# A recommender tower on one core: who empties the turned parts, and when

**Profile.** The page is one execution under the profiler, slowest core; times in us unless marked ns, Lnnn a source line. Parts: engine busy times, 40 slices in busy tenths (PEclk is TensorE's granted clock), DMA queues, the critical chain, the costliest instruction groups (busy, mean ns, idle before and its releaser), DMA issues.

```text
span 113.4 us, 3721 instructions
## 1 busy us (share of the span) xinstructions
PE 101.9 (90%) x1564; PEld 84.9 (75%) x1564; DVE 85.4 (75%) x181; ACT 78.8 (69%) x196; POOL 67.6 (60%) x71
## 2 busy tenths in 40 slices
PE   4988999997998996979599989989979997999992
PEld 4956865875786873759389787976979996997990
DVE  4599999999999999993494883883948869591110
ACT  5179999999999969954462996781937868462111
POOL 2777878877687777777767776777777300000000
PEclk9999999999999999999958999999999999999999
DMA  3899895774858779931221222122222100000000
GB/s 51 238 314 360 301 320 137 267 238 138 263 134 299 208 243 388 377 128 39 62 52 52 66 54 53 46 69 52 52 56 65 49 6 3 6 6 0 0 0 1
DMA packets 6119, 14.72 MB, mean 130 GB/s; under 512 B 1995, under 2 KB 1995, under 8 KB 5974
## 3 DMA queue, kind: packets, MB, share of 16 engines
q1 hardware_dynamic: 4034, 10.27, 28.2%
q0 software_dynamic: 2048, 4.20, 12.7%
q10 hardware_dynamic: 20, 0.02, 0.1%
HBM read 14.48 MB, written 0.00 MB: 128 GB/s over the span
## 4 chain that ended last, share of the span: by engine, by line
DVE 42%; PE 40%; issue 10%; ACT 5%; POOL 1%; DVEq 0%; POOLq 0%
DVE onehot L428 25%; PE mlp_ps L327 12%; PE dots L301 10%; DVE hot_low L435 9%; PE mlp_ps L339 5%; DVE pairs L193 4%; ACT pairs L516 4%; PE turned L285 4%; PE mlp_ps L317 3%; PE mlp_ps L271 3%; DVE vecs L171 2%; PE turned L352 2%; DVE vecs L170 2%; PE mlp_ps L347 1%; ACT h_sb L564 1%
## 5 line engine op out<-in xcount | busy, mean ns | idle before, releaser
L241 POOL DMA_INDIRECT gathered<-table,rows x64 | 66.9, 1045 | 20.8 <-issue 19.2
L428 DVE TENSOR_TENSOR onehot<-mlp_ps,hot_rows_sb 128x1536 fp32r<-128x1536 f32 x20 | 34.2, 1750 | 1.2 <-PE mlp_ps L252 1.2
L516 ACT ACTIVATE pairs<-dots 32x80 f32<-32x80 f32 (+3 forms) x112 | 25.6, 228 | 8.9 <-PE dots L301 7.0
L193 DVE COPY pairs<-dots 32x80 f32<-32x80 f32 (+3 forms) x112 | 25.8, 230 | 7.7 <-PE dots L301 5.4
L271 PE MATMUL mlp_ps<-onehot,hot_high 128*128 128x512 f32 (+1 forms) x88 | 24.5, 404 | 3.3 <-DVE onehot L428 2.7
L271 PEld LDWEIGHTS mlp_ps<-onehot,hot_high 128*128 128x128 f32 x88 | 15.1, 197 | 10.2 <-DVE onehot L428 5.2
L271 PE MATMUL mlp_ps<-onehot,hot_low 128*128 128x512 f32 (+1 forms) x88 | 20.4, 374 | 0.3 <-DVE hot_low L435 0.3
L327 PE MATMUL mlp_ps<-pairs,w1p_sb 128*128 128x128 f32 x160 | 20.2, 275 | 0.0
L327 PEld LDWEIGHTS mlp_ps<-pairs,w1p_sb 128*128 128x128 f32 x160 | 19.0, 192 | 0.0
L271 PEld LDWEIGHTS mlp_ps<-onehot,hot_low 128*128 128x128 f32 x88 | 15.3, 188 | 3.7 <-DVE hot_low L435 0.5
L301 PE MATMUL dots<-vecs 128*32 128x27 f32 x1024 | 13.7, 199 | 2.0 <-DVE vecs L171 0.8
(11 more groups left out here) (34 smaller groups left out, 58.4 us busy)
## 6 DMA issues: line engine op xcount, KB each, us to landing
hot_sb<-hot_table SPq DMA_DIRECT2D x10, 512.0 KB, 4.0
wide_ids<-hot_ids SPq DMA_DIRECT2D x10, 256.0 KB, 4.7
w1p_sb<-w_pairs SPq DMA_DIRECT2D x1, 1280.0 KB, 8.3
gathered<-table,rows POOLq DMA_INDIRECT x64, 4.0
w_sb<-w SPq DMA_DIRECT2D x1, 512.0 KB
dense_sb<-dense_t SPq DMA_DIRECT2D x1, 256.0 KB, 9.7
w1d_sb<-w_dense SPq DMA_DIRECT2D x1, 256.0 KB, 10.4
ids_sb<-ids_and_base SPq DMA_DIRECT2D x1, 36.0 KB, 1.9
```

Of the source, the lines that this page charges most:

```text
L193: copied = copy(dst, cols.rearrange("p g t -> p t g"))
L241: nc.gpsimd.indirect_dma_start(gathered[:, h, c, :], None, table, bass.IndirectOffsetOnAxis(rows[:, h, c:c + 1].bitcast(u32), 0),).then_in ...
L428: nc.vector.tensor_tensor(onehot[:, f % 2, k:k + n, :], ids_ps(f).unsqueeze(1).to_broadcast([P, n, B]), hot_rows_sb[:, k:k + n].unsqueeze( ...
L516: return nc.scalar.activation(dst, src, ACT.Copy)
```

**Starting point.**

- median of 3 runs: 114.56 us (114.41 to 114.81)
- the profiled execution: 115.23 us, of which the span from first to last instruction is 113.4 us
- TensorE busy: 101.9 us (90%), weight loads 84.9 us
- VectorE busy: 85.4 us (75%)
- ScalarE busy: 78.8 us (69%)
- GpSimd busy: 67.6 us (60%)
- mean granted TensorE clock: 0.985 of full speed

**Task.**

```python
e = stack([tbl_f[ids[:, f]] for f in range(26)], axis=1)      # 512 x 26 x 128
T = concatenate([r_dense[:, None, :], e], axis=1)             # 512 x 27 x 128
z = einsum('bnd,bmd->bnm', T, T)[:, iu0, iu1]                 # pairs n < m
h = concatenate([z, r_dense], axis=1)                         # 512 x 479
h = maximum(h @ W_top1 + b_top1, 0)                           # 512
h = maximum(h @ W_top2 + b_top2, 0)                           # 256
y = h @ W_top3                                                # 1
```

**Change tried.** For the parts 0 to 3, those turned during the look-ups, ScalarE now does all of the emptying, with the repeats copied from PSUM as before. From part 4 on (half 2 and later), VectorE empties the even parts without the repeats, and ScalarE makes the repeats from the columns already in `vecs`, just ahead of emptying the odd part; for that it waits for VectorE's part of the same half. TensorE's waits follow the new counts. In the last tile both engines empty the last half's parts after the first four of the seven pieces of products(6) and not after all of them, and VectorE's copy of the third layer's output of tile 1 comes after the rest of the pieces. After the loop TensorE does block 0 of tile 3's first layer ahead of the third layer of tile 2.

```diff
--- before.py
+++ after.py
@@ -162,13 +162,28 @@
         stored = sem("stored")
 
 
+
+        BEHIND = len(TURN_AT)
+
+
+        def out_by_dve(n):
+            return max(0, (n - BEHIND + 1) // 2)
+
+        def out_by_act(n):
+            return n if n <= BEHIND else BEHIND + (n - BEHIND) // 2
+
         def evacuate(copy, n):
             half, k = divmod(n, PARTS)
             src = turned[:, n % 2, 0:PART * P].rearrange("p (f j g) -> p j g f", j=4, g=HALF // 4)
             at = k * 2 * PART
-            if k == 0:
+            if k == 0 and n < BEHIND:
                 copy(vecs[:, half, :, :, V:QUAD].rearrange("p g j f -> p j g f"), src[:, :, :, 0:COPIES])
             return copy(vecs[:, half, :, :, at:at + 2 * PART].rearrange("p g j f -> p j g f"), src)
+
+
+        def repeat(copy, half):
+            return copy(vecs[:, half, :, :, V:QUAD].rearrange("p g j f -> p (g j) f"),
+                        vecs[:, half, :, :, 0:COPIES].rearrange("p g j f -> p (g j) f"))
 
 
         def column(col):
@@ -279,7 +294,9 @@
                 n = half * PARTS + k
                 if n >= 2:
 
-                    pe.wait_ge((vecs_dve, vecs_act)[n % 2], n // 2)
+                    if out_by_dve(n - 1):
+                        pe.wait_ge(vecs_dve, out_by_dve(n - 1))
+                    pe.wait_ge(vecs_act, out_by_act(n - 1))
                 pe.wait_ge(landed[n], 16 * PART)
                 for c in range(PART):
                     last = nc.tensor.transpose(turned[:, n % 2, c * P:(c + 1) * P],
@@ -289,8 +306,9 @@
             def dot_products(h):
 
                 n = (h + 1) * PARTS
-                pe.wait_ge(vecs_dve, (n + 1) // 2)
-                pe.wait_ge(vecs_act, n // 2)
+                if out_by_dve(n):
+                    pe.wait_ge(vecs_dve, out_by_dve(n))
+                pe.wait_ge(vecs_act, out_by_act(n))
                 pe.wait_ge(columns_ready, 1 if h < EARLY else 2)
                 if h >= 2:
                     pe.wait_ge(pairs_dve, h - 1)
@@ -409,8 +427,9 @@
                 first_layer(t - 1, 3)
                 second_layer(t - 1)
             t = TILES - 1
+            first_layer(t, 0)
             third_layer(t - 1)
-            for i in range(N1):
+            for i in range(1, N1):
                 first_layer(t, i)
             second_layer(t)
             third_layer(t)
@@ -478,8 +497,6 @@
             dve.wait_ge(hot_rows_ready, 1)
             for f in range(NH):
                 look_up(f)
-                if f - 1 in TURN_AT:
-                    turned_out(*TURN_AT[f - 1])
             dve.wait_ge(small_in, 48)
             for t in range(TILES):
                 h = PER_TILE * t
@@ -491,11 +508,12 @@
                     continue
                 if 1 < t < TILES - 1:
                     turned_out(h + 1, 0)
-                products(h)
+                products(h, range(0, 4))
+                if t + 1 == TILES:
+                    turned_out(h + 1, 0)
+                products(h, range(4, len(PIECES)))
                 if t >= 2:
                     third_layer(t - 2)
-                if t + 1 == TILES:
-                    turned_out(h + 1, 0)
                 first_layer(t - 1, 0)
                 if t + 1 < TILES:
                     turned_out(h + 2, 0)
@@ -547,8 +565,11 @@
 
             def turned_out(half, k):
                 n = half * PARTS + k
-                if n % 2 == 1:
+                if n % 2 == 1 or n < BEHIND:
                     act.wait_ge(turned_ready, n + 1)
+                    if n >= BEHIND:
+                        act.wait_ge(vecs_dve, out_by_dve(n))
+                        repeat(copy, half)
                     evacuate(copy, n).then_inc(vecs_act, 1)
 
             def products(h, part=range(len(PIECES))):
```

**Effect.** Faster: a run takes 0.9% less time than it did.

The changed kernel takes 113.44 us (median of 14 runs, 112.91 to 113.92) against 114.48 us (14 runs, 114.18 to 115.28): ratio 0.991, 95% interval 0.989 to 0.993, so 1.04 us faster. The forecast was 1.59 faster.

A forecast was written before the change was run, and what follows sets the result against it. VectorE, without a gap, bounds the look-ups; later, products, copies and layers hand over to each other. Terms -1.4 + 0.46 + 0.5 - 0.82 - 0.33 = -1.59 take 114.56 to 112.97 us, say 113.0; range 111.8 to 114.2.

The forecast's parts named there:

- look-ups: Parts 0 to 3: with ScalarE emptying them, the look-ups end earlier and the whole kernel gains 1.4 us.
- repeats, halves 2 to 7: Tiles: ScalarE's repeats delay its block 3 at halves 4 and 6, costing +0.46 and +0.5 us.
- part 14 between pieces, and the order: Last tile: emptying part 14 earlier (-0.82 us) and block 0 ahead of third_layer(2) (-0.33 us).
- Look-ups at their end: VectorE ends at 48.96, ScalarE's last one-hot block at 49.39, low products start at about 49.58, 1.43 us earlier.
- r: Price of one 128x320 repeat on ScalarE, taken as 0.41 us, between 0.34 and 0.71.
- The sign that was named: Trace of the changed kernel: ScalarE's repeat rows near 0.43 us long would show the forecast right.
- Stall and clock, 0: Tile 0: TensorE's 1.45 us stall at 56.90 and the low clock after it move along unchanged, 0 us.
- The gathers cap this nowhere: Last tile: gathers don't limit the part 14 gain, as DMA is quiet from 90.5 and last transposes come about 92.9.
- Part 14: Last tile: emptied after eight of fourteen copies of products(6), it removes TensorE's wait ahead of products(7), -0.82 us.
- first_layer(3, 0): After the loop: block 0 ahead of third_layer(2) covers TensorE's wait there, 0.86 - 0.53, so -0.33 us.
- Its pairs ... are there first: Last first layer: block 0's pairs are ready because ScalarE copies them ahead of its second-layer block; supports -0.33 us.
- Weights late: Rival, end of look-ups: TensorE stands until 51.4 for late weights, total gain only 0.9 us, 113.7; chance 0.10.

The follow-up runs named there:

- after_again: The changed kernel unaltered, measured a second time on another chip: 113.22 us against 114.77 for the kernel before, ratio 0.987.
- before_again: The kernel before the change, unaltered, traced a second time at full granted clock: 114.07 us, span 112.3.
- tail_only: Kernel before with only the last tile's order changed (pieces split, block 0 ahead of third layer): 113.32 us against 114.35, ratio 0.9906.
- repeats_only: Kernel before with only the repeats of halves 2 to 7 moved to ScalarE: 116.19 us against 114.35, ratio 1.015.
- order_only: Kernel before with only block 0 of the last first layer put ahead of third_layer(2): 113.87 us against 114.0, ratio 0.998.
- after: The changed kernel's first traced execution, at clock 1.0: 113.07 us, span 111.3; median of its 14 runs 113.44.
- weights_first: Changed kernel with two of three weight loads ahead of the last row of ids in SP's queue: 113.19 us against 114.17 before, ratio 0.9925.
- no_repeats: Changed kernel with repeats of halves 2 to 7 left to VectorE out of PSUM: 112.31 us against 114.35 before, ratio 0.983.
- lookups_only: Kernel before with only ScalarE emptying parts 0 to 3 in the look-ups: 113.40 us against 114.35, ratio 0.9924.
- short_gather: Changed kernel without the last four of its 64 gathers, part of the input replaced: 112.72 us against 114.0 before, ratio 0.988.
- few_gathers: Changed kernel gathering only halves 0 and 1, most of the input replaced: 112.03 us against 114.77 before, ratio 0.978.
- put_off: Changed kernel with VectorE repeating from vecs after its emptying, halves 4 and 6 after block 2: 112.19 us against 114.0 before, ratio 0.983.
- shifted: Changed kernel with four more warm-up matmuls near the start of TensorE's list: 113.43 us in a single run.

**Why the prediction was right, and where not.**

The direction held, and so did the mechanism of the look-ups, of the repeats and of part 14, each at its own place; the sum was 0.55 too large. (On the chip of `after_again` the gain was 1.55, as forecast; there it was before that ran slower, so I do not count it for the prediction.) The parts alone say where:

| term | forecast | measured alone |
|---|---|---|
| look-ups | -1.4 | -0.95 |
| repeats, halves 2 to 7 | +0.96 | +0.5 to +1.1, by leaving them out |
| part 14 between pieces, and the order | -1.15 | -1.03, of which the order -0.13 |

- *Look-ups at their end*: right to 0.2. VectorE ended at 48.96, as forecast; ScalarE's last block came at 49.21 (forecast 49.39), the low products at 49.49 (49.58).
- *r*: 0.41 to 0.42 start to start in halves 2 to 6, as taken, and 0.54 in the last half (93.18 to 93.72). The sign that was named, rows near 0.43 long, did not come: a row is 0.53 long, but rows overlap. The Trainium skill ("ScalarE: Activation LUTs", What ACT_TABLE_LOAD costs) would give, as an estimate, 0.36, less than any of these rows.
- *Stall and clock, 0*: held on the whole. There are three stalls in tile 0 and not one, and their sum varies with the execution: 2.36, 2.87, 2.36 and 2.99 in the four traces with the look-ups of before (`before_again`, tail_only, repeats_only, order_only), 2.72, 2.28, 2.34, 2.14, 2.93 and 3.28 in six with the new ones (after, after_again, weights_first, no_repeats, lookups_only, short_gather). The first layer of tile 0 starts at 65.05 to 65.58 in those, mean 65.40, and at 63.50 to 64.67 in these, mean 63.97: 1.43 earlier, of the 1.5 that the low products come earlier. The pair of traces shown above, with 0.36 lost, has by chance a short sum beside a long one. The low clock does not go with the stall: `after` (1.47) and `few_gathers` (1.62) have as long a first stall as before (1.45) and stay at 1.0, `put_off` (1.47) falls to a mean of 0.66 in 55 to 60.
- *"The gathers cap this nowhere"*: the step that failed, and the largest error. The sentence stands in the term for part 14, and for the look-ups nothing was asked at all: -1.4 at the low products was carried to the end as it was. I looked at when the last gather lands and not at what TensorE does beside gathers, nor at GpSimd's list, which does not come forward with the rest. In `before_again` products(6) start at 89.08, behind the start of the last gather (88.35), and take 1.26. Products that start ahead of the last gather take longer:

| kernel | products(6) start | last gather starts | their length |
|---|---|---|---|
| no_repeats | 87.36 | 88.79 | 1.82 |
| lookups_only | 87.41 | 88.79 | 1.79 |
| put_off | 87.66 | 88.78 | 1.96 |
| weights_first | 88.50 | 88.78 | 1.60 |
| after | 88.65 | 88.80 | 1.50 |
| before_again | 89.08 | 88.35 | 1.26 |
| shifted | 89.14 | 88.79 | 1.26 |
| after_again | 89.36 | 88.79 | 1.26 |
| few_gathers | 87.28 | no gathers then | 1.26 |

  In `shifted` the last gather, 0.94 long, still has 0.6 to run when the products start, and they take no longer for it; so it is not any overlap with GpSimd's row that costs. A lead of 1.7 at products(6) is 1.1 at their end and, in `lookups_only`, 0.83 at their copies. That is what is missing from the look-ups' gain: 1.5 at the low products (49.51 in the mean of nine traces with the new look-ups, 51.02 with the old ones), 0.95 at the end. In the trace of after, whose lead there is small, it is 0.25, and the landing of the last gathers takes 0.18 more, so in that execution the sentence was wrong in its own sense too.
- *Repeats*: +0.54 at half 4 and +0.52 at half 6 in the trace, from the start of the second layer to the next products, at the two places named and for the reason named. (For half 6 the prediction's own numbers, 89.45 + 0.05 - 88.94, give 0.56, not the 0.5 that went into the sum.) `repeats_only` shows both again, and a third place that the full change avoids only through its last step.
- *Part 14*: the wait went and nothing took its place (-0.86 in the trace, -0.82 forecast).
- *first_layer(3, 0)*: the second step that failed, -0.13 for -0.33. "Its pairs ... are there first" took ScalarE's order for TensorE's. On ScalarE the copies stand ahead of its half of the second layer, but TensorE does not need that half before block 0: it comes there at 100.25, and the copies end at 100.43. By the rows of after against `before_again`: third_layer 0.52 instead of 0.85 and second_layer 1.84 instead of 1.93; but block 0 takes 1.29 instead of 1.12, as its pairs come late, and the dense pair of block 1, now behind the third layer, 0.33 instead of 0.22: -0.33 - 0.09 + 0.17 + 0.11 = -0.14.
- *Weights late*: did not occur in after (no gap at 50.58): the last load is issued 0.56 later than in `before_again` (40.47 against 39.91) and lands earlier all the same (50.4 against 50.9). It cost 0.25 in `after_again` and 0.95 in `shifted`, where the first layer of tile 0 came at 64.57; but in `short_gather`, with no such wait, it came at 64.67. As a rival it came true in some executions; at the median `weights_first` gives it nothing.

Open: by which way gathers slow the small products, why GpSimd ends 0.45 later with the new look-ups, and why the weights land between 50.0 (`lookups_only`) and 51.4 (`shifted`) in different executions. That the stalls are the loading of instructions rests on the times of the transfers.

**What to carry to other kernels.**

Ask of every gain what the work will meet when it comes earlier: a list with a pace of its own, here GpSimd's gathers, does not come along, and running beside it took half of the lead in `lookups_only`. Before moving work to a less busy engine, list what is queued behind it there in every stage: the same move was worth 1.5 us at the end of the look-ups, where ScalarE had 2.6 us to spare, and cost 0.5 to 1.1 us where ScalarE's next instruction was what TensorE wanted. Where a change has parts, run each alone: here leaving one out raised the gain from 1.0 (1.55 in the second measurement) to 2.0 us.

**What the runs showed of the hardware.**

TensorE stopped for 0.2 to 1.6 us at fixed places of its list, 126 or 127 recorded pairs of matmul and weight load apart, and every such stall ended 1.25 to 1.57 us behind the end of a packet of 16384 bytes in a queue of kind "instruction". The Trainium skill ("Runtime: NRT & Kernel Launch", Instruction fetch mechanics) has instructions refilled in blocks of 16 KiB, 256 instructions, and calls the cost of a crossing mostly hidden: the distance of the stalls and the size of the packets agree with such a block, the price here does not agree with the word.

The 128 products of products(4) take 1.78 to 1.88 us in twelve traces with gathers beside them (2.01 in `put_off`) and 1.29 in `few_gathers`, without them, at the same granted clock of 1.0.
